# Last node of an attention graph: norms, residual and store unit by unit instead of in groups of four batches

## What was changed

Six stages of a unit of the last node become stages of the pipeline, in steps behind its output: transpose, copy and statistics of norm a in step u+8; powers of norm a at its end; apply a, gain, offset and statistics of norm b in step u+9; apply b, residual and store in step u+10. The first such unit is 80 (step 88), and the last step is 105 in place of 102. GpSimd does gain, offset and residual; ScalarE copies the transposed unit out of PSUM. The helpers `row_variances` (bn_stats, bn_aggr, add of epsilon, on VectorE), `row_powers` (pow with exponent -0.5, on GpSimd), `row_biases` (VectorE) and `apply_norm` (ScalarE, one activation for each tile) are as before, now with 2 tiles at a time in place of 8.

```diff
-LAST_STEP = UNITS - 1 + N_LAG
+Y_LAG = N_LAG + 1
+LAST_STEP = UNITS - 1 + Y_LAG + 2
+FIRST_LAST = UNITS - BATCH
...
-        JOBS = {"q": 0, "k": 0, "o": N_LAG, "m": M_LAG, "v": V_LAG, "qh": 0}
+        JOBS = {"q": 0, "k": 0, "y": Y_LAG, "o": N_LAG, "m": M_LAG, "v": V_LAG, "qh": 0}
...
         def dve_step(dve, s):
...
-                dve_last(dve, (s, h))
+                dve_last(dve, s, h)
...
+            dve_last_statistics(dve, s)
...
         def pool_step(pool, s):
             p, m = s, s - M_LAG
-            pool_last(pool, (s, 0))
-            if exists(m):
-                pool_split_max(pool, m)
-            if exists(p):
-                pool_split(pool, "k", p)
-            if exists(p):
-                pool_split(pool, "qh", p)
+            for h in range(HEADS):
+                if h == 0 and exists(m):
+                    pool_split_max(pool, m)
+                pool_last(pool, s, h)
+                if h == 2 and exists(p):
+                    pool_split(pool, "k", p)
+                if h == 5 and exists(p):
+                    pool_split(pool, "qh", p)
...
+    def batch(s, lag):
+        b = s - lag - FIRST_LAST
+        return b if 0 <= b < BATCH else None
+
+    def pe_last(pe, s, h):
+        b = batch(s, Y_LAG)
+        if h == 1 and b is not None:
+            u = FIRST_LAST + b
+            free_bank(pe, "y", s)
+            pe.wait_ge(drained["o"], u + 1)
+            for t in range(TILES):
+                ins = nc.tensor.transpose(bank_of("y", u)[:, t * D:(t + 1) * D],
+                                          node[:, PLACE[NODES - 1], b * SEQ + t * P:b * SEQ + (t + 1) * P], ident[:, :])
+            ins.then_inc(written["y"], 1)
+
+    def act_last(act, s, h):
+        b, d, f = batch(s, Y_LAG), batch(s, Y_LAG + 1), batch(s, Y_LAG + 2)
+        if h == 1 and d is not None:
+            apply_norm(n_a, act, d, tiles(z, d), tiles(raw, d))
+        if h == 2 and f is not None:
+            if f >= 2:
+                act.wait_ge(stored[f % 2], 16 * (f // 2))
+            apply_norm(n_b, act, f, tiles(o, f), tiles(z, f))
+        if h == 3 and b is not None:
+            act.wait_ge(written["y"], b + 1)
+            nc.scalar.copy(raw[:, b % 2].rearrange("p t d -> p (t d)"), bank_of("y", FIRST_LAST + b)[:, 0:TILES * D]
+                           ).then_inc(drained["y"], 1)
+
+    def dve_last(dve, s, h):
+        b, d, f = batch(s, Y_LAG), batch(s, Y_LAG + 1), batch(s, Y_LAG + 2)
+        if h == 0 and d is not None:
+            row_biases(n_a, dve, d)
+        if h == 0 and f is not None:
+            row_biases(n_b, dve, f)
+
+    def dve_last_statistics(dve, s):
+        b, d = batch(s, Y_LAG), batch(s, Y_LAG + 1)
+        if b is not None:
+            dve.wait_ge(drained["y"], b + 1)
+            row_variances(n_a, dve, b, tiles(raw, b))
+        if d is not None:
+            dve.wait_ge(offset_added, d + 1)
+            row_variances(n_b, dve, d, tiles(z, d))
+
+    def pool_last(pool, s, h):
+        b, d, f = batch(s, Y_LAG), batch(s, Y_LAG + 1), batch(s, Y_LAG + 2)
+        if h == 2 and d is not None:
+            pool.wait_ge(n_a.applied, TILES * (d + 1))
+            nc.gpsimd.tensor_tensor(z[:, d % 2], z[:, d % 2], row_of(gain), ALU.mult).then_inc(gained, 1)
+            pool.wait_ge(gained, d + 1)
+            nc.gpsimd.tensor_tensor(z[:, d % 2], z[:, d % 2], row_of(offset), ALU.add).then_inc(offset_added, 1)
+        if h == 3 and f is not None:
+            pool.wait_ge(n_b.applied, TILES * (f + 1))
+            nc.gpsimd.tensor_tensor(o[:, f % 2], o[:, f % 2], x1t[:, f // GROUP, :, f % GROUP, :], ALU.add).then_inc(o_ready, 1)
+        if h == 7 and b is not None:
+            row_powers(n_a, pool, b)
+        if h == 7 and d is not None:
+            row_powers(n_b, pool, d)
+
+    def sp_last(sp, s):
+        f = batch(s, Y_LAG + 2)
+        if f is not None:
+            sp.wait_ge(o_ready, f + 1)
+            sp.dma_start(v["out"][f].rearrange("(t l) d -> l t d", t=TILES), o[:, f % 2]).then_inc(stored[f % 2], 16)
```

More of the change, by code:

```diff
@@ L31 @@
 V_LAG, A_LAG, M_LAG, B_LAG, E_LAG, N_LAG = 1, 3, 4, 5, 6, 7
-LAST_STEP = UNITS - 1 + N_LAG
-LAST_OUTPUT = LAST_STEP
+Y_LAG = N_LAG + 1
+LAST_STEP = UNITS - 1 + Y_LAG + 2
+FIRST_LAST = UNITS - BATCH
 A_BANKS, J_BANKS = 2, 2
-BEHIND = (LAST_STEP + 1, 0)
 SLOTS = 5
@@ L607, in attend @@
         bank_j = [ps(f"bank_j{i}", [P, 512]) for i in range(J_BANKS)]
-        JOBS = {"q": 0, "k": 0, "o": N_LAG, "m": M_LAG, "v": V_LAG, "qh": 0}
-        ORDER = list(JOBS)
+        JOBS = {"q": 0, "k": 0, "y": Y_LAG, "o": N_LAG, "m": M_LAG, "v": V_LAG, "qh": 0}
         TENSOR = {"qh": 0, "k": 1}
@@ L630, in exists, with has @@
             return 0 <= u < UNITS
+        def has(job, u):
+            return exists(u) and (job != "y" or u >= FIRST_LAST)
+        TURNS = [(job, s - lag) for s in range(LAST_STEP + 1) for job, lag in JOBS.items() if has(job, s - lag)]
+        TURN = {use: i for i, use in enumerate(TURNS)}
         def bank_of(job, u):
-            return bank_j[((u + JOBS[job]) * len(ORDER) + ORDER.index(job)) % J_BANKS]
+            return bank_j[TURN[job, u] % J_BANKS]
         def bank_free(pe, job, s):
[L637 to L643, removed]
+            before = TURN[job, s - JOBS[job]] - J_BANKS
+            if before >= 0:
+                other, u = TURNS[before]
+                pe.wait_ge(drained[other], u + 1 - (FIRST_LAST if other == "y" else 0))
         def at(n, u):
@@ L731, in pe_step @@
             for h in range(HEADS):
-                pe_last(pe, (s, h))
                 if exists(a):
@@ L740, in pe_step @@
                     pe_projection(pe, "k", s)
+                pe_last(pe, s, h)
                 if h == 2 and exists(f):
@@ L794, in act_step @@
             for h in range(HEADS):
-                act_last(act, (s, h))
+                act_last(act, s, h)
                 if exists(b):
@@ L934, in sp_step, with run @@
                 sp_save(sp, "qh", p)
-        pe_last, act_last, pool_last, dve_last, sp_last = last_norms(
-            nc, c, v, PLACE[1], ([bank_a[:, i].rearrange("p t k -> p (t k)") for i in range(2)], bank_b), a_drained, exp_done, drained["o"])
-        def run(eng, step, last):
+            sp_last(sp, s)
+        pe_last, act_last, pool_last, dve_last, dve_last_statistics, sp_last, sp_stored = last_norms(nc, c, v, PLACE[1], bank_of, bank_free, written, drained)
+        def run(eng, step):
             for s in range(LAST_STEP + 1):
                 step(eng, s)
-            last(eng, BEHIND)
         block = c.enter_context(nc.Block())
@@ L947, in _ @@
         def _(pool):
-            run(pool, pool_step, pool_last)
+            run(pool, pool_step)
         @block.scalar
         def _(act):
-            run(act, act_step, act_last)
+            run(act, act_step)
         @block.vector
         def _(dve):
-            run(dve, dve_step, dve_last)
+            run(dve, dve_step)
         @block.tensor
         def _(pe):
-            run(pe, pe_step, pe_last)
+            run(pe, pe_step)
         @block.sync
         def _(sp):
-            run(sp, sp_step, sp_last)
@@ L967, in last_norms @@
-def last_norms(nc, c, v, place, banks, scores_read, exps_done, node_ready):
+            run(sp, sp_step)
+            sp_stored(sp)
+def last_norms(nc, c, v, place, bank_of, free_bank, written, drained):
     node, ident, x1, gain, offset = v["node"], v["ident"], v["x1"], v["gain"], v["offset"]
     sem = lambda n: c.enter_context(nc.semaphore(n))
[L973 to L1079, removed]
-            for t in range(TILES):
[L1081 to L1085, removed]
-    def pe_last(pe, moment):
-        if moment == (LAST_OUTPUT - 1, 0):
-            pe_turn(pe, 0)
-        if moment == (LAST_OUTPUT, 5):
-            pe_turn(pe, 1)
-        if moment == BEHIND:
-            pe_turn(pe, 2)
-            pe_turn(pe, 3)
-    def dve_last(dve, moment):
-        if moment == (LAST_OUTPUT - 1, 0):
-            dve_measure(dve, 0)
-        if moment == (LAST_OUTPUT - 1, 7):
-            row_biases(n_a, dve, 0)
-        if moment == (LAST_OUTPUT, 4):
-            dve_gain(dve, 0)
-        if moment == (LAST_OUTPUT, 5):
-            dve_measure(dve, 1)
-        if moment == BEHIND:
-            dve_behind(dve)
-    def act_last(act, moment):
-        if moment == (LAST_OUTPUT, 2):
-            act_normed(act, 0)
-        if moment == BEHIND:
-            act_behind(act)
-    def pool_last(pool, moment):
-        if moment == (LAST_OUTPUT - 1, 0):
-            row_powers(n_a, pool, 0)
-        if moment == (LAST_OUTPUT, 0):
-            pool_offset(pool, 0)
-        if moment == BEHIND:
-            pool_behind(pool)
-    def sp_last(sp, moment):
-        if moment == BEHIND:
-            store(sp)
-    return pe_last, act_last, pool_last, dve_last, sp_last
@@ new lines, in last_norms @@
+    width = 2 * TILES * D
```

(19 more changed lines are left out.)

## What the kernel has to compute

```python
x = L0_attn_u                                   # (16, 256, 128) float32
x = x + layernorm(conv_and_skip(layernorm(x)))  # first part, called x1 in the kernel
# second part: six attention nodes, 8 heads of 16, each node reads up to five nodes before it
for c in range(6):
    q, k, v = (ew[c, i] * (nodes[src_i] @ We[e_i] + be[e_i]) for i in range(3))
    nodes[c] = act_w[c] * mha(q, k, v, Wq[c], Wk[c], Wv[c], Wo[c]) + q
y = layernorm(nodes[5], eps=1e-6) * ln_g + ln_b     # norm a, gain, offset
x = x + layernorm(y, eps=1e-5)                      # norm b, residual: the output
```

## Where the time went without the edit

| | |
|---|---|
| time, median of 3 (lowest, highest) | 980.47 us (980.27, 982.33) |
| the profiled execution, its own time | 983.03 us |
| its span | 981.2 us |
| mean granted TensorE clock | 0.955 |
| busy share: TensorE, VectorE, GpSimd, ScalarE | 90%, 80%, 70%, 65% |
| chain that ended last: TensorE's share | 75% |

### Profiler output for the unedited kernel

One profiled execution on the slowest core, in us unless ns is written; L12 is line 12 of the kernel. 1 busy time (PEld: TensorE's weight loads), 2 busy tenths in 40 slices (PEclk: granted clock), 3 DMA queues, 4 the chain that ended last, 5 costly groups with the idle time before them and its releaser, 6 DMA issues.

```text
span 981.2 us, 23637 instructions
## 1 busy us (share of the span) xinstructions
PE 882.8 (90%) x7677; PEld 583.0 (59%) x7677; DVE 788.8 (80%) x1765; ACT 642.0 (65%) x1470; POOL 685.8 (70%) x1213
## 2 busy tenths in 40 slices
PE   5697649999999999999999999999999999998720
PEld 3344536666666666666666666666666666665420
DVE  6988347888888888888888888888888888887676
ACT  4274526777777777777777777777777776775545
POOL 7460287777777777777777777777777777773155
PEclk9899689999999999999999999999999999999955
DMA  7000097777777777777777877777777787784002
GB/s 209 28 1 0 20 275 231 230 229 226 229 225 230 230 227 230 230 232 225 234 228 218 243 213 244 225 231 221 228 235 225 219 240 211 228 238 140 3 0 86
DMA packets 226054, 186.78 MB, mean 190 GB/s; under 512 B 18298, under 2 KB 204302, under 8 KB 225934
## 3 DMA queue, kind: packets, MB, share of 16 engines
q1 hardware_dynamic: 221038, 184.10, 63.3%
q10 hardware_dynamic: 4896, 1.18, 0.6%
HBM read 93.87 MB, written 90.18 MB: 188 GB/s over the span
## 4 chain that ended last, share of the span: by engine, by line
PE 75%; DMA 3%; DVE 3%; POOL 3%; ACT 2%; issue 1%; SPq 0%; ACTq 0%; POOLq 0%; DVEq 0%
PE bank_c L711 19%; PE bank_a L687 18%; PE bank_b L699 17%; PE bank_j L727 4%; PE bank_j L665 4%; PE bank_j L663 4%; PE bank_j L673 4%; PE bank_j L668 4%; DMA qs<-max_rows 3%; PE bank_j L720 2%; ACT node L193 1%; DVE na_stats L147 1%; POOL nb_inv L178 1%; ACT probs L761 0%; DVE nb_stats L147 0%
## 5 line engine op out<-in xcount | busy, mean ns | idle before, releaser
L820 DVE TENSOR_REDUCE neg_max<-bank_a 128x2 f32<-128x512 f32 x768 | 506.7, 672 | 148.9 <-PE bank_a L687 148.6
L761 ACT ACTIVATE probs<-bank_b 128x512 f32<-128x512 f32 x768 | 452.2, 601 | 209.0 <-PE bank_b L699 207.7
L687 PE MATMUL bank_a<-ks,qs 112*128 112x256 bf16 x1536 | 297.8, 275 | 7.6 <-DMA qs<-parts_scratch 5.2
L699 PE MATMUL bank_b<-qs,ks 115*128 115x256 bf16 x1536 | 294.9, 273 | 7.7 <-DMA qs<-max_rows 5.4
L687 PEld LDWEIGHTS bank_a<-ks,qs 112*128 112x128 bf16 x1536 | 134.0, 98 | 147.8 <-DVE neg_max L820 42.4
L711 PE MATMUL bank_c<-probs,values 128*32 128x256 f32 x3072 | 205.6, 385 | 0.1
L699 PEld LDWEIGHTS bank_b<-qs,ks 115*128 115x128 bf16 x1536 | 148.0, 98 | 35.1 <-DMA qs<-max_rows 9.4
L874 POOL TENSOR_TENSOR q_parts<-q_rest,zeros 128x256 bf16<-128x256 f32 x96 | 70.1, 730 | 95.3 <-ACT q_rest L771 95.3
L711 PEld LDWEIGHTS bank_c<-probs,values 128*32 128x32 f32 x3072 | 80.4, 109 | 61.0 <-issue 20.3
L874 POOL TENSOR_TENSOR k_parts<-k_rest,zeros 128x256 bf16<-128x256 f32 x96 | 70.0, 729 | 44.2 <-ACT k_rest L769 44.2
L878 POOL TENSOR_TENSOR q_parts<-q_rest,zeros 128x256 bf16<-128x256 f32 x96 | 69.8, 727 | 7.5
(11 more groups left out here) (135 smaller groups left out, 1056.6 us busy)
## 6 DMA issues: line engine op xcount, KB each, us to landing
ks<-parts_scratch SPq DMA_DIRECT2D x96, 448.0 KB, 3.9
qs<-parts_scratch SPq DMA_DIRECT2D x96, 448.0 KB, 3.9
parts_scratch<-k_parts SPq DMA_DIRECT2D x192, 192.0 KB, 2.4
parts_scratch<-q_parts SPq DMA_DIRECT2D x192, 192.0 KB, 2.4
parts_scratch<-k_parts SPq DMA_DIRECT2D x96, 64.0 KB, 2.4
parts_scratch<-q_parts SPq DMA_DIRECT2D x96, 64.0 KB, 2.4
x<-in_L_attn_u SPq DMA_DIRECT2D x8, 256.0 KB, 6.7
out<-node SPq DMA_DIRECT2D x8, 256.0 KB, 2.4
```

The source lines that it names most:

```text
L687: ins = nc.tensor.matmul(bank_a[:, n % A_BANKS, t, :], q_[0:STACK, head, t * P:(t + 1) * P], k_[0:STACK, head, :], start=True, stop=True)
L699: ins = nc.tensor.matmul(bank_b[h % 2][:, t * SEQ:(t + 1) * SEQ], k_[:, HEAD[h], t * P:(t + 1) * P], q_[:, HEAD[h], :], start=True, stop=True)
L761: nc.scalar.activation(probs[:, h, :], bank_b[h % 2][:, :], ACT.Exp).then_inc(exp_done, 1)
L820: nc.vector.tensor_reduce(neg_max[u % 2][:, HEAD[h], :], bank_a[:, n % A_BANKS], axis=AX.X, op=ALU.max, negate=True).then_inc(a_drained, 1)
```

## Measured

Run time went up by 1.4%.

The changed kernel takes 995.21 us (992.31 to 996.15, 4 runs) against 980.37 us before: the ratio is 1.0143, with a 95% interval of 1.0116 to 1.0169. It is slower, by 1.4%.

What follows compares the result with a forecast made beforehand. GpSimd was to replace TensorE as the bound in steps 90 to 95. From 980.5 us, 33 less at the end and 25 more in the steps before it gave 973, rounded up to 974 us, range 962 to 988.

Steps and rivals of the forecast that it cites:

- 21 us in place of 53.9: Behind the last Exp: a chain of one unit's norms was estimated at 21 us instead of 53.9, 33 us less.
- GpSimd replaces TensorE as the bound: Steps 90 to 95: GpSimd's added work was to set the pace instead of TensorE, which set 8.1 us before.
- a step of 10.7 us: Steps 90 to 95, GpSimd's list: 6.4 + 0.7 gaps + 2.2 passes + 1.0 powers + 0.4 waits makes 10.7 us.
- VectorE's stop for the powers: Steps 90 to 95: VectorE, with about 2.4 us of added work, stands still until the powers come, about 10 us.
- the 2.6 forecast: Steps 90 to 95: each was to lose 2.6 us; with about 3 for steps 88 and 89 together, 18.5.
- Steps 96 to 98 ... come to about 30 at VectorE's pace.: Steps 96 to 98: from 23.4 us to about 30, with the wait for a late transfer gone; 6.5 us more.
- the way to slower: Engine order locks eleven steps to 12 us, TensorE's clock drops to 0.56: 44 us lost, 991 us; slower overall given 0.22.
- In the two steps with Exp alone ScalarE has room.: The two steps with Exp alone: ScalarE has room for the added work; no loss was put into the sum.
- 33 less and 25 more: Whole kernel: 33 us saved behind the last Exp, 25 us lost in the steps from 88 to 98.

## Looking back

### Why the prediction was wrong

The main cause of the slowdown is the place of the norms' statistics in VectorE's list. They stand at the end of a step, with a wait for GpSimd's powers behind them and the next step's first row maximum after that. For 3.1 us VectorE takes no maxima; TensorE, which fills two score banks ahead, stops for 1.6 to 2.9 us, once in each of steps 89 to 98. In steps 88 to 98 TensorE waited 24.4 us for VectorE, where it had waited 0.6 before. Moving the statistics to the middle of the step, with the powers put earlier to match, cut that wait to 5.7 us and the kernel from 995.2 to 977.2 us.

- *"21 us in place of 53.9" behind the last Exp.* Right: 22.9 us were measured, 31 less than before. The chain of one unit was sized to within 2 us; its links were not measured one by one.
- *"GpSimd replaces TensorE as the bound", with a step of 10.7 us.* This step failed. The sum itself was good, in part by luck: with the statistics moved into the middle of the step, where GpSimd hardly stands still, a step takes 10.54 us. Two powers cost 1.4 us in place of the 1.0 put in, and gaps and waits 0.8 in place of 1.1. But the sum was taken for the time of a step, as if the busiest engine's list had to be all of it. VectorE's stop for the powers was seen, and counted in VectorE's own list alone; that TensorE would stand still with it was not counted. In the order of the change a step is a ring (maxima, statistics, powers, biases, maxima, scores), in which engines wait in turn: 11.2 us, and 12.6 when the clock falls. Steps 90 to 95 lost 3.8 us each in place of the 2.6 forecast. With GpSimd's passes cut from 256 columns to two, its work fell by 1.6 us a step, the steps did not move, and the kernel still took 993.3 us.
- *"Steps 96 to 98 ... come to about 30 at VectorE's pace."* The same fault, larger: 36.3 us. GpSimd does 4.3 us a step there, VectorE is busy for 8.8, and the steps still take 11.6 to 13.1.
- *The clock, named only in the way to slower.* TensorE's granted clock did fall, to 0.86 on average in every other step of 90 to 95, to 0.74 in step 96 and to 0.85 in 97 and 98, each time after TensorE had stood idle for 2.4 to 2.9 us: in step 96 within that time, in step 91 1.4 us after it. The short steps between begin with the same 2.4 us of idle time, and there it held. Five matmuls that nobody reads, put into that gap, held it at 1.00, and the kernel took 987.1 us, 8 less. It follows from the wait and is not the cause: the steps stayed at 11.2 and 10.4. The Trainium skill, TensorE: Matmul & The Clock Gate, Part 1, says that the low clock is the engine's default and activity releases the high one; the trace agrees, since the added matmuls alone brought 0.86 and 0.74 to 1.00.
- *"In the two steps with Exp alone ScalarE has room."* They cost 3.7 us more. The clock was 0.78 there, but with the statistics in the middle of the step it was 1.00 and the two took 15.2 us all the same; what costs the time was not taken apart.
- *The sum.* Forecast was 33 less and 25 more. Measured was 31 less and 42 more (26.8 in steps 88 to 95, 11.7 in 96 to 98, 3.7 in the two after them), with 1.8 us of difference before the change acts. The way to slower was named in kind (the order locks the steps to 12 us and the clock drops), with 991 us; steps 88 to 98 took 11.7 us on average, but most of what they lost was waiting (TensorE idle for 29.1 us, before 3.9), and the clock's part only 8 us of 42. It had been given too small a chance.

What stays open: of the 38.5 us that steps 88 to 98 lost, 18.5 came back with the statistics and powers moved, which was done in one edit, and 4.6 more with GpSimd's passes cut to two columns on top, in a single run of 970.0 us. The other 15.4 were not taken apart. In that last kernel VectorE is busy for 8.6 of a 10 us step, and TensorE waits 10 us in all, over steps 88 to 98, for two of ScalarE's operations, the eviction of k and the copy of the transposed unit, which stand behind the applies; an order of ScalarE that puts both ahead of the applies was not tried.

### What to carry to other kernels

When work moves into a pipeline that one engine paces, do not price a step by the longest engine's sum alone. Follow the ring of hand-overs through the new operation, and ask how far the pacing engine can run ahead (here two banks) while another engine does the new work in one piece. Put the new work where its engine waits for the pacing engine anyway: here the same operations made the kernel 1.4% slower at the end of the step and 0.4% faster in its middle. And moving the operation that waits to a later place can load another engine: the biases two heads later (999.9 us) took 10 us of one wait away and made 12 us of another.

### What the runs showed of the hardware

The power on GpSimd falls more slowly than its columns: 1647 ns for eight columns, 702 for two, while a subtraction of sixteen takes 220. A line through the two times, an estimate, gives 0.16 us for a column and 0.39 that remain.

An operation of VectorE with two inputs in SBUF was held up beside GpSimd: with the statistics inside the step, the bias of norm a (two columns) took 0.60 us while GpSimd split q, against 0.16 in the changed kernel, where GpSimd was between two powers. The Trainium skill, SBUF — State Buffer, "Who interferes with whom", says that such an operation shares an interface with GpSimd's reads and one of the two is blocked; the 0.60 agrees, and the operation ended with GpSimd's. It is not only operations with two inputs: the addition of epsilon for norm b, with one, took 0.73 us beside GpSimd's residual pass, against 0.17 in the changed kernel, and it too ended with the pass. With the pass cut to two columns it took 0.17 again.
